# Second expert layer: the sync engine's weight loads held after the eighth unit until the first row tile has landed

## The chip, the cores and the metric

One core of a Trainium2 chip runs the whole program. The metric is the device time of one execution in microseconds (us); lower is better. Engines are named as in the profile: PE (TensorE, with its weight loads as PEld), DVE (VectorE), ACT (ScalarE), POOL (GpSimd) and SP (SyncE, which only issues DMAs and waits here). A name with a q behind it (SPq, ACTq, POOLq) is an instruction of that engine's sequencer.

## The reference, cut to what matters

Two transformer-like layers over x of shape 32 x 32 x 512 (1024 tokens, 512 wide), each with a cross attention, a self attention and a mixture of experts. The change touches only the last of the six stages, the second mixture of experts:

```python
scores = jnp.einsum('btd,ed->bte', x, gate_w)                  # 8 experts
topk_scores, topk_idx = jax.lax.top_k(scores, 2)               # 2 per token
topk_probs = jax.nn.softmax(topk_scores, axis=-1)
h12 = jnp.einsum('btd,ehd->bteh', x, w12)                      # hidden 2 x 1024
hidden = jax.nn.silu(h12[..., :1024]) * h12[..., 1024:]
expert_out = jnp.einsum('bteh,edh->bted', hidden, w3)
y = jnp.sum(total_probs[..., None] * expert_out, axis=-2)      # added to x
```

All of it is float32. The kernel splits each float32 operand into a high part (fp32r) and a low part and makes a product out of three matmuls (lines 140 to 142).

## The kernel before

The stages run one after another, with the parts AB, C, DE and F; C and F are the two mixtures of experts and share their code: `Plan` (from L1239), `routing` (from L1298) and `experts` (from L1485). In F there is no shared expert (`plan.shared` is 0), U = 8 units per expert, R = 12 slots for split weights, and 2 staging buffers.

**Routing.** The gate's products are ranked on DVE, and every token gets, for each of its 2 choices, a slot in an array of rows sorted by expert. Each expert's rows are padded to tiles of 128 rows; 23 tiles are worked on.

**Scatter.** At the head of `experts`, POOL issues 16 indirect DMAs (L1585, 8 token tiles by 2 choices), each of which writes 128 rows of 2064 bytes (512 features and 4 numbers) from on-chip memory to `e_sorted` in DRAM. They share one semaphore, `plan.s_scattered`.

**Weight units.** A unit is 128 hidden features of one expert: 768 KB, loaded by SP through `load_unit` (L1294, the DMA is L1296). The 64 units (8 ranks of experts by 8) are loaded in order. Units 0 to 11 each have a landing place of their own (`tail_F`), units 12 and 13 go to the staging buffers (`rest_F`), and from unit 14 on SP waits at L1568 until POOL has split the unit that lies in the buffer. So at the start nothing holds SP before unit 14: it issues 14 loads in a row. All of SP's loads go through one queue (q1), ACT's through another (q10), the scatters through q0.

**Splitting.** ACT makes the high part (L1628) and DVE the low part (L1712) of units 0 to 11; POOL does both (L1607, L1609) from unit 12 on, after PE has finished with the weights in the slot. ACT splits the first 6 units (`START`) before anything else; units 6 and 7, 8 and 9, 10 and 11 follow in pairs, in the first three steps of the first tile, each pair behind the step's silu (L1687).

**Rows.** After its sixth unit ACT calls `first_rows` (L1664): it waits for all 16 scatters and then issues the loads of row tiles 0 and 1 (L1631), 258 KB each, with the semaphores `s_rows[0]` and `s_rows[1]`. PE transposes a tile (L1845), ACT and DVE split it (L1636, L1783), and then PE starts the up products of the tile with the first pair of units (L140 to L142). Every later row tile is loaded two tiles ahead. A tile has 4 steps, each of two units: up products, silu on ACT (L1685), multiply on DVE (L1812), transposes (L1902), split (L1819, L1821), down products. ACT's instruction `ready` (L1662) tells PE that the units of a step are split.

**End.** The weighted result of each tile is stored to `e_y_scratch` (L1648, L1651); at last POOL gathers and adds the rows (L1552), and SP stores x.

The function that SP runs is the one the change is in:

Of the kernel before, what the change touches and what calls it, by code (L numbers as in the profile page):

```python
# [94 lines left out]
def build(nc, d, out):  # L95
    with ExitStack() as ctx:
# [5 lines left out]
        def sem(name):  # L102
            layer_sems.append(nc.alloc_semaphore(name=name))
            return layer_sems[-1]
# [1380 lines left out]
        def experts(tag, plan, w, to=None):  # L1485
# [3 lines left out]
            U, R, K, FIRST_TILES = plan.units, plan.slots, plan.choices, plan.shared  # L1489
# [21 lines left out]
            s_rows, s_stored = ([sem(f"{tag}_{n}{u}") for u in range(2)] for n in ("rows", "stored"))  # L1511
# [47 lines left out]
            with nc.Block() as block:  # L1559
                @block.sync  # L1560
                def _(eng):
                    eng.wait_ge(s_tables, 1)
                    for n in range(plan.preloaded, units):
                        r = n // U - plan.first
                        if n % U == 0 and r < E:
                            e = eng.value_load(plan.expert.bitcast(U32)[0:1, r:r + 1], min_val=0, max_val=E - 1)
                        if n >= R + STAGED:
                            eng.wait_ge(s_split, n - STAGED + 1)  # L1568
                        elif n >= R and n - R < plan.preloaded:
                            eng.wait_ge(s_split, n - R + 1)  # L1570
                        plan.load_unit(eng, w, n, e if r < E else E)
                    if to is not None:
                        s_out = sem("x_stored")
                        for half in range(2):
                            own = slice(half * NT // 2, (half + 1) * NT // 2)
                            for t in range(NT)[own]:
                                eng.wait_ge(s_got[t], 16 * K)
                            eng.dma_start(to[:, own, :], x[:, own, :]).then_inc(s_out, 16)
                        eng.wait_ge(s_out, 32)
# [783 lines left out]
        for part in ("AB", "C", "DE", "F"):  # L2363
            if not set(part) & set(d.get("stages", "ABCDEF")):
                continue
            with ExitStack() as stack:
# [3 lines left out]
                if part in ("C", "F"):  # L2370
# [3 lines left out]
                    plan = Plan(0 if part == "C" else 1)  # L2374
# [98 lines left out]
```

## Time and profile before

| what | value |
|---|---|
| median of 3 runs | 2039.45 us (2036.78 to 2045.35) |
| the profiled execution | 2039.55 us |
| its span, first to last instruction | 2037.7 us |
| PE busy | 1751.1 us, 86% |
| POOL busy | 816.6 us, 40% |
| DVE busy | 896.6 us, 44% |
| ACT busy | 602.4 us, 30% |
| mean granted clock of PE | 0.921 of full |
| 16 DMA engines, q1 (SP) / q0 (POOL) / q10 (ACT) | 27.3% / 5.4% / 5.4% of the span |

Part F's expert stage starts at about 1557 us in the span, when POOL issues its first scatter (1557.67 us), and ends with the span. The shares of the whole span say little of the place of the change; the rows below are from the stretch 1557 to 1640 us, from the steady stretch behind it, and from the same place in the first layer (part C, 480 to 540 us), where 32 scatters stand beside 9 unit loads.

### The profile page before, as it was taken

Reading aid. Unit: us, or ns where it says so; the run is one execution under the profiler, and the core shown is the slowest. Engines: PE = TensorE matmul, PEld = TensorE weight load, DVE = VectorE, ACT = ScalarE, POOL = GpSimd, SP = SyncE. Lnnn points to the kernel's source line nnn. Section 1 sums busy time; section 2 is a strip of 40 time slices with the busy share of each in tenths; the row PEclk is TensorE's granted clock in tenths of the full one; section 3 lists DMA queues with packets and bytes.
Section 4 is the critical chain, followed back from the end, with each engine's and each line's share of the span. In section 5 each row is a group of like instructions: output and inputs, shape, how many; then the busy total and the mean of one; then the engine's idle time right before and its main releaser. Section 6 shows DMA issues by size and latency. Waiting matters only on the chain. (4 is left out here: it accounts for less than half of the span.)

```text
span 2037.7 us, 38262 instructions
## 1 busy us (share of the span) xinstructions
PE 1751.1 (86%) x13882; PEld 1408.1 (69%) x13882; DVE 896.6 (44%) x1782; ACT 602.4 (30%) x1213; POOL 816.6 (40%) x542
## 2 busy tenths in 40 slices
PE   5785999883899997899999999968783598999999
PEld 4443777662687786788888888756562486878877
DVE  4545262447567844133333322345565433333332
ACT  3112151441233334233333343335353211111111
POOL 1001332104548985232333333222103099793922
PEclk8996999986899998999999999977896799999999
DMA  6692001853557796111111111010333455452534
GB/s 219 218 345 84 25 1 63 311 210 152 212 177 230 252 228 184 32 32 43 31 31 32 40 31 32 11 47 7 138 128 145 181 169 183 148 181 87 180 68 98
DMA packets 108938, 254.08 MB, mean 125 GB/s; under 512 B 9712, under 2 KB 26736, under 8 KB 108816
## 3 DMA queue, kind: packets, MB, share of 16 engines
q1 hardware_dynamic: 77472, 189.86, 27.3%
q0 software_dynamic: 10752, 25.34, 5.4%
q10 hardware_dynamic: 20592, 37.22, 5.4%
q8 instruction: 82, 1.34, 0.3%
q14 instruction: 40, 0.33, 0.1%
HBM read 182.24 MB, written 70.13 MB: 124 GB/s over the span
## 5 line engine op out<-in xcount | busy, mean ns | idle before, releaser
L140 PE MATMUL banks<-ra_DE 128*128 128x258 f32 (+2 forms) x912 | 318.4, 350 | 30.2 <-ACT fa_DE L2144 8.5
L141 PE MATMUL banks<-ra_DE 128*128 128x258 f32 (+2 forms) x912 | 308.3, 339 | 0.0
L142 PE MATMUL banks<-ra_DE 128*128 128x258 f32 (+2 forms) x912 | 307.7, 338 | 0.0
L140 PE MATMUL banks<-weights_F,rest_r_F 128*128 x552 | 229.6, 416 | 15.8 <-ACTq L1662 13.3
L140 PEld LDWEIGHTS banks<-ra_DE 128*128 128x128 f32 (+1 forms) x912 | 175.8, 193 | 62.6 <-ACT fa_DE L2144 14.8
L141 PE MATMUL banks<-weights_F,rest_r_F 128*128 x552 | 218.4, 396 | 0.0
L142 PE MATMUL banks<-weights_F,rest_r_F 128*128 x552 | 218.3, 395 | 0.0
L142 PEld LDWEIGHTS banks<-ra_DE 128*128 128x128 f32 (+1 forms) x912 | 176.1, 193 | 18.7
L141 PEld LDWEIGHTS banks<-ra_DE 128*128 128x128 f32 (+1 forms) x912 | 176.6, 194 | 15.7
L1609 POOL TENSOR_TENSOR weights_F<-rest_F,weights_F 128x1536 fp32r<-128x1536 f32 x52 | 182.1, 3502 | 4.2
L2111 POOL TENSOR_TENSOR fa_DE<-fa_DE 128x1028 f32<-128x1028 f32 x32 | 60.9, 1902 | 254.4 <-DVE fa_DE L2207 254.4
L2198 DVE TENSOR_TENSOR fa_DE<-banks,fa_DE 128x512 f32<-128x512 f32 x64 | 44.3, 692 | 229.9 <-PE banks L142 229.9
L140 PEld LDWEIGHTS banks<-weights_F,rest_r_F 128*128 128x128 f32 x552 | 105.5, 191 | 37.0 <-issue 18.5
L140 PE MATMUL banks<-weights_C,rest_r_C 128*128 (+1 forms) x298 | 126.6, 425 | 2.7 <-DVE rest_r_C L1821 2.0
L1685 ACT ACTIVATE rest_F<-banks 128x256 f32<-128x256 f32 x92 | 35.6, 387 | 309.2 <-PE banks L142 309.2
L142 PEld LDWEIGHTS banks<-weights_F,rest_r_F 128*128 128x128 f32 x552 | 105.1, 190 | 23.5
L141 PEld LDWEIGHTS banks<-weights_F,rest_r_F 128*128 128x128 f32 x552 | 106.0, 192 | 18.1
L142 PE MATMUL banks<-weights_C,rest_r_C 128*128 (+1 forms) x298 | 117.9, 396 | 0.0
L141 PE MATMUL banks<-weights_C,rest_r_C 128*128 (+1 forms) x298 | 117.5, 394 | 0.0
L1607 POOL CAST weights_F<-rest_F 128x1536 fp32r<-128x1536 f32 x52 | 76.4, 1469 | 98.0 <-PE banks L142 95.8
L2102 POOL TENSOR_TENSOR ra_DE<-fa_DE,ra_DE 128x1032 fp32r<-128x1032 f32 x32 | 77.3, 2416 | 89.4 <-ACT ra_DE L2136 89.4
L1819 DVE CAST rest_r_F<-banks 128x256 fp32r<-128x256 f32 x92 | 39.1, 425 | 150.2 <-PE banks L1902 150.2
(482 smaller groups left out, 3504.7 us busy)
## 6 DMA issues: line engine op xcount, KB each, us to landing
rest_F<-in_L_units SPq DMA_DIRECT2D x52, 768.0 KB, 4.2
rest_C<-in_L_units SPq DMA_DIRECT2D x28, 768.0 KB, 4.8
fa_DE<-in_ctxT SPq DMA_DIRECT2D x32, 514.0 KB, 4.0
e_sorted<-zeros_AB SPq DMA_DIRECT2D x1, 12220.0 KB, 36.8
rest_C<-e_sorted ACTq DMA_DIRECT2D x47, 260.0 KB, 5.0
e_y_scratch<-zeros_AB SPq DMA_DIRECT2D x1, 12032.0 KB, 67.7
e_y_scratch<-rest_C ACTq DMA_DIRECT2D x47, 256.0 KB, 4.8
tail_F<-in_L_units SPq DMA_DIRECT2D x12, 768.0 KB, 18.2
```

Of the source, the lines that this page charges most:

```text
L140: pe.matmul(psum, lh, rh, start=first, stop=False)
L141: pe.matmul(psum, lh, rl, start=False, stop=False)
L142: return pe.matmul(psum, ll, rh, start=False, stop=last)
L1607: pool.tensor_copy(hi, raw).then_inc(s_pair, 1)
L1609: pool.tensor_tensor(lo, raw, hi.bitcast(F32), ALU.subtract).then_inc(s_split, 1)
L1685: act.activation(sg, banks[:, HB + n % 2, :].rearrange("p (u k t) -> p u k t", u=2, k=2)[:, :, 0, :], ACT.Silu).then_inc(s_sg, 1)
L1819: dve.tensor_copy(hh_, turned).then_inc(s_hh, 1)
L2102: pool.tensor_tensor(cx[u][1], stg[u], cx[u][0].bitcast(F32), ALU.subtract).then_inc(s_cl, 1)
L2111: pool.tensor_tensor(pr[u][:, :, 0:S], pr[u][:, :, 0:S], rinv[:, u, :].unsqueeze(2).to_broadcast([P, DC, S]), ALU.mult).then_inc(s_pn, 1)
L2198: dve.tensor_tensor(v[u][:, k, :], banks[:, k, :], bvb, ALU.add).then_inc(s_v, 1)
```

## The change

Ahead of the load of unit 8, in the second layer alone, SP waits until the semaphore of row tile 0 has reached 16, that is, until the row load that ACT issues after the scatters has landed. Units 0 to 7 are issued as before; units 8 to 13 are issued behind the wait, and all later ones as before.

```diff
@@ -1568,6 +1568,9 @@
                             eng.wait_ge(s_split, n - STAGED + 1)
                         elif n >= R and n - R < plan.preloaded:
                             eng.wait_ge(s_split, n - R + 1)
+                        if not plan.shared and n == U:
+
+                            eng.wait_ge(s_rows[0], 16)
                         plan.load_unit(eng, w, n, e if r < E else E)
                     if to is not None:
                         s_out = sem("x_stored")
```

## Rows read from the trace of the kernel before

**Rows 1.** Chain of waits, 1575 to 1630 us: start us, us, what.
```profile
1578.54 11.23 DMA e_sorted<-rest_F
1589.85 6.48 DMA rest_F<-e_sorted
1596.37 1.13 PE banks L1845 x4
...
1598.98 0.79 PE banks L140
```

**Rows 2.** Busy time by stretch: length, PE, PEld, DVE, ACT, POOL, clock, DMA, GB/s.
```profile
1560.00:1590.00 30.00, 0.00 (x0) 0.00 (x0) 16.23 (x31) 8.89 (x6) 15.23 (x15) 0.50 1.00 389
1590.00:1600.00 10.00, 2.13 (x6) 1.55 (x7) 1.07 (x3) 0.60 (x1) 0.00 (x0) 0.50 1.01 410
1603.00:1604.00 1.00, 1.00 (x4) 0.51 (x2) 0.00 (x0) 0.00 (x0) 0.00 (x0) 0.81 0.00 0
```

**Rows 3.** The sync engine's issues on the timeline, then units 6 and 7 of L1296.
```profile
1560.13 8.27 SPq L1296 DMA_DIRECT2D tail_F<-in_L_units  x12
1568.60 7.76 SPq L1296 DMA_DIRECT2D rest_F<-in_L_units  x2
...
DMA to landing us min/median/max: 19.3/20.5/21.7
```

**Rows 4.** DMA view, 1558 to 1585.5 us: packets, MB, share of 16 engines.
```profile
q1 hardware_dynamic: 1156, 6.33, 60.9%
q0 software_dynamic: 1101, 3.69, 33.6%
```

**Rows 5.** DMA view, 1585.5 to 1590 us.
```profile
q1 hardware_dynamic: 240, 1.36, 72.4%
q0 software_dynamic: 179, 0.54, 29.7%
```

**Rows 6.** DMA view, first layer, 522 to 528 us: GB/s in 40 slices, then q0.
```profile
GB/s 444 416 416 333 444 416 361 388 361 388 444 444 333 416 361 333 361 416 444 416 333 388 361 305 444 416 416 416 361 361 361 305 416 444 305 139 56 28 28 55
...
q0 software_dynamic: 632, 2.08, 91.8%
```

**Rows 7.** DMA view, 1590 to 1596.4 us.
```profile
q1 hardware_dynamic: 431, 2.35, 88.4%
q10 hardware_dynamic: 175, 0.33, 13.5%
```

**Rows 8.** L1631 to landing: row tile 0; first layer's first two; then 1597 to 1640 us.
```profile
DMA to landing us min/median/max: 6.5/6.5/6.5
...
DMA to landing us min/median/max: 3.0/3.0/3.0
...
DMA to landing us min/median/max: 2.6/2.7/3.2
```

**Rows 9.** Timeline: DVE's last of units 0 to 5, then ACT's units 8 and 9.
```profile
1581.68 1.76 DVE L1712 TENSOR_TENSOR weights_F<-tail_F,weights_F 128x1536 fp32r<-128x1536 f32 x1 [1.34 <-ACT weights_F L1628]
...
1608.38 2.85 ACT L1628 ACTIVATE weights_F<-tail_F 128x1536 fp32r<-128x1536 f32 x2
```

**Rows 10.** DMA issues of the page (median to landing), then POOL's waits, 1600 to 2038 us.
```profile
rest_F<-in_L_units SPq DMA_DIRECT2D x52, 768.0 KB, 4.2
...
POOL weights_F L1607 <- PE banks L142: 95.8, 5, 49.9
...
POOL weights_F L1607 <- DMA rest_F<-in_L_units: 1.9, 3, 1.2
```

**Rows 11.** PE's waits, 1640 to 2038 us, then three stretches behind such waits.
```profile
PE banks L140 <- ACTq L1662: 12.5, 4, 5.3
...
1731.50:1738.30 6.80, 6.71 (x20) 5.33 (x21) 1.27 (x3) 0.39 (x1) 6.64 (x4) 0.63 0.46 138
...
1826.00:1833.00 7.00, 6.98 (x19) 5.52 (x20) 1.27 (x3) 0.39 (x1) 6.84 (x4) 0.57 0.51 155
...
1938.00:1945.00 7.00, 6.89 (x32) 5.70 (x33) 2.12 (x5) 0.39 (x1) 6.08 (x4) 1.00 0.64 84
```

## The prediction

> **What bounds the kernel now.** I read the page first and saw that its shares can't answer the question: the change sits in one place near 1560 us, so what counts is which wait ends last there. The chain of waits says it. The last scatter, issued at 1578.54, takes 11.23 us to its semaphore; then the load of row tile 0 takes 6.48 us; only then, at 1596.37, does PE transpose and at 1598.98 start its first product [rows 1]. In the busy time by stretch PE does nothing from 1560 to 1590 while the DMA engines are full (share 1.00 at 389 GB/s, then 1.01 at 410) [rows 2]. ACT and DVE are no part of it: the first six units are split by 1583.4 [rows 9], before the scatters are in. So the stage opens behind two transfers that are slow because the DMA engines are full, and anything that makes row tile 0 land sooner moves all that follows.
>
> What fills the engines? SP issues twelve units in 8.27 us from 1560.13 and two more behind them [rows 3], 14 x 0.786 MB = 11.0 MB; the sixteen scatters bring 4.2 MB. One queue works in order: units 6 and 7 were issued by 1564.4 and landed 19.3 and 21.7 us later, unit 7 at about 1586.1 [rows 3]. By 1585.5 SP's queue had moved 6.33 MB [rows 4], and eight units are 6.29 MB. So units 8 to 13 start moving only at about 1585.5. Until then the change cannot alter anything: the same eight units and the same scatters share the engines in the same way. This is the first thing to see, for the plain account (six units less, 4.72 MB at 410 GB/s, 11.5 us) is too large: most of those bytes now move behind or beside things that do not wait for them.
>
> **The change part by part.**
>
> *Tail of the scatters.* At 1585.5 they have moved 3.69 MB [rows 4]; 0.54 MB is left, which before shared the engines with unit 8 (1.36 MB on q1 in the same 4.5 us) [rows 5] and whose semaphore came at 1589.85, when ACT went on [rows 1], 4.35 us later. With q1 empty the nearest row is the first layer, where the unit loads ended while scatters were queued: q0 alone then moved at about 390 GB/s (2.08 MB, nearly all of it in the first 5.3 us, 35 of the 40 slices) [rows 6]. 0.54 MB at 390 GB/s is 1.4 us. From the last byte to the semaphore I add 0.8 us, an estimate (the shortest row load of 0.26 MB lands in 2.6 us [rows 8], of which 0.65 is transfer and the rest lies on both sides of it). 1585.5 + 1.4 + 0.8 = 1587.7, a gain of 2.1 us. Bounds: 0, if the scatters are paced by something other than q1, and 2.9, if the tail costs nothing (4.35 - 1.4). I take 2.1, since the first layer is the same situation.
>
> *Load of row tile 0.* Before 6.5 us, beside 2.35 MB of q1 against 0.33 MB of q10 [rows 7, 8]. With an empty q1 the nearest rows are the first layer's two first row loads, 3.0 us each, issued back to back as here, and the later single ones, median 2.7 [rows 8]. I take 3.0: a gain of 3.5 us, bounds 0 and 3.9 (6.5 - 2.6). Row tile 0 lands at 1587.7 + 3.0 = 1590.7 instead of 1596.3.
>
> A rule speaks against this term. The row shows q10 with an eighth of the bytes while q1 is backed up. The Trainium skill, "DMA: Bandwidth & Descriptors", section on queues, rings and completion order, has every DMA engine go round robin between its queues at packet granularity. By an equal share the row load would have taken only the time of its own bytes once more, 3.0 + 0.6 = 3.6 us, and taking the units away would save 0.6 there and 2.7 in all. The trace has 6.5, so equal byte shares are not what this load got.
>
> *The added wait.* It is one semaphore wait on SP. Queued behind it on SP: the issues of units 8 to 13, which before were done by 1576.4 [rows 3], and all later ones. No store and no row load is behind it, for ACT issues those, and the scatters are POOL's. The wait can't block its own release: ACT needs units 0 to 5 and the scatters for the row load, and these are ahead of it.
>
> Who waits for units 8 to 13? SP goes on at 1590.7. The first of them meets only the end of row tile 1's load; a unit alone takes 4.2 us [rows 10], and each further one 0.786 MB / 410 GB/s = 1.9 us. With 0.5 us for the row bytes: unit 8 at 1595.4, 9 at 1597.3, 10 at 1599.2, 11 at 1601.2, 12 at 1603.1, 13 at 1605.0. ACT takes units 8 and 9 at 1608.38 [rows 9], shifted by 5.6 at 1602.8: 7.4 us of cover for unit 8 and, 1.4 later, 7 for unit 9; the pair 10 and 11 is taken a step later still. POOL first takes unit 12 when PE is through with a slot: its last scatter is issued at 1578.54 [rows 1], and the 49.9 us that it then waits for PE [rows 10] end near 1629, near 1624 after the change: 20 us of cover. If the cover were gone, each us of lateness of unit 8 would cost up to one us, since the steps of the first tile follow each other in series. Price of the wait: 0. Bounds: 0, and 1 us should the six loads disturb the loads of later rows.
>
> *What is late next.* The opening is a chain of PE, ACT and DVE from row tile 0 on, in which units 6 to 11 are split at their steps; none of it depends on the clock of the wall but on its predecessor, so it moves as a block. Behind it POOL's long idle times end on PE (95.8 us in 5) and hardly on weight loads (1.9 us in 3) [rows 10]: POOL starts when PE leaves a slot, PE then waits for POOL in four places (12.5 us) [rows 11]. Both sides shift together, so nothing absorbs the gain.
>
> **Sum.** 2.1 + 3.5 = 5.6 us, 0.27%. The profiled execution took 2039.55 us (span 2037.7, 1.85 us around it), so 2033.95; against the median of 2039.45 it is 2033.85. I say 2033.9. Bounds of the terms: gain 0 to 6.8, less up to 1.
>
> **PE's clock** adds a spread. PE is at half level (0.50, 1.2 GHz) in the opening and comes to full in the stretch 1603 to 1604 (0.81) [rows 2], 4.4 us after its first product; the new start has the same work ahead of it, and I let it move along. But of the stalls for POOL some are followed by low clock and some not: 0.63 in 6.8 us and 0.57 in 7.0 us at two restarts, 1.00 at another [rows 11]. Low time is (1 - 0.63) x 2 x 6.8 = 5.0 us and 6.0 us, and half of it is lost: 2.5 and 3.0 us. The Trainium skill, "TensorE: Matmul & The Clock Gate", part 1 on the clock gate, calls the activity window free-running; if so, a shift of 5.6 us can redraw which of the stalls falls.
>
> **The rivals.**
>
> *Only half of it comes.* The row load stays slow for another reason than q1 (it reads rows just written), gain 2.1, 2037.3; or the scatters are paced by themselves, gain 3.5, 2035.9. For it: the rates rest on another layer. Against: that layer shows both relieved. The rule of equal shares would give 2036.8 and belongs here. Chance 0.15.
>
> *The clock goes well:* both low restarts stay at full level, 5.5 us more: 2028.4. Chance 0.08.
>
> *The clock goes badly:* the two other restarts of the four fall as well, 2 x 3.0 = 6 us, which eats the gain: 2039.9. Chance 0.08.
>
> *Slower through late units.* The held loads come too late for ACT's conversion of unit 8 in the second step, and PE, which waits for the split, idles again; it decides from unit 8 landing past 1602.8, and costs more than it brings past 1608.4. At the wait of the unit 6 before, 19.3 us to landing, it would land at 1610.0 and lose 7.2: 2041.1. For it: loads did take 20 us in this stage. Against: these had up to 11 MB queued with them, the new ones 5. Chance 0.03.
>
> *It does nothing:* the wait is passed too early, or some other traffic fills the gap: 2039.5. The semaphore is new in this stage and row tile 0's is its first count, which speaks against. Chance 0.04.
>
> **How the numbers follow.** The forecast has 0.62, with a range of its own of 2031.5 to 2037. Range for 8 in 10: from the good clock, 2028.5, to the bad one, 2040. About 0.5% (10.2 us) is what a measurement of this kernel can tell from no change. Faster than that needs the good clock and a little more, 0.05; slower needs late units in a form that I can't derive, 0.03; within it 0.92.
>
> **What would show it.** In the changed trace: SP's ninth load issued near 1591 and not by 1566; the last scatter landed near 1587.7 (11.2 to 9.1 us); row load at 3.0 us; PE's first product near 1593.4; ACT at L1628 without a wait for its seventh to twelfth unit; POOL's first L1607 5.6 us earlier. The forecast is wrong if row tile 0 lands after 1593, if ACT waits for unit 8, or if the shift at the first product is not found again at the end other than by stretches of low clock.

## The result and the profile after

| | before | after |
|---|---|---|
| median | 2041.39 us (20 runs) | 2036.45 us (20 runs) |
| ratio to before, 95% interval | 1 | 0.9977, 0.9966 to 0.9988 |
| span of the profiled execution | 2037.7 us | 2033.9 us |
| SP's first load of the stage | 1560.13 | 1563.04 |
| last scatter's semaphore after that load | 29.72 us | 27.64 us |
| load of row tile 0 | 6.48 us | 2.63 us |
| PE's first transpose after that load ("the stretch") | 36.24 us | 30.31 us |
| from this transpose to the end of the span | 441.3 us | 440.55 us |

The ratio is 4.7 us of 2041 (2.4 to 6.9); 5.6 us were forecast. It lies inside 0.5%, but clear of 1. In microseconds 2033.9 were forecast and 2036.45 measured; 1.9 of these 2.55 us are the kernel before, whose median was 2039.45 over 3 runs and is 2041.39 over 20. One of these 20 is a slow run of 3978 us, which the ratio leaves out.

In a single execution the stage starts where the noise of the 1560 us ahead of it puts it (2.9 us later in this one), so everything below is counted from SP's first load (POOL's first scatter is issued 2.5 us ahead of it in all ten kernels). SP's issues on the timeline show the wait in place: eight loads, then nothing until 1593.47, just after the row load landed.

```profile
1563.04 4.61 SPq L1296 DMA_DIRECT2D tail_F<-in_L_units  x8
...
1593.47 2.13 SPq L1296 DMA_DIRECT2D tail_F<-in_L_units  x4
...
1595.80 0.86 SPq L1296 DMA_DIRECT2D rest_F<-in_L_units  x2
```

The chain of waits of the changed kernel (start us, us, what) answers to [rows 1]. The two transfers that open the stage are both shorter. The last scatter's 6.15 us have to be read with care: POOL issued it at 1584.44, 21.4 us after SP's first load, where before it was 18.4; what counts is when it is in, 1590.68, which is 27.64 us after the first load instead of 29.72.

```profile
1584.44 6.15 DMA e_sorted<-rest_F
1590.68 2.63 DMA rest_F<-e_sorted
1593.35 1.13 PE banks L1848 x4
...
1595.95 0.79 PE banks L140
```

The DMA view of the last 2.4 us ahead of the row load (1588.3 to 1590.7; packets, MB, share) has SP's queue empty, one packet, and the scatters alone; in [rows 5] the same place had 1.36 MB of q1 beside them.

```profile
q0 software_dynamic: 149, 0.47, 48.3%
q1 hardware_dynamic: 1, 0.00, 0.0%
```

And ACT's timeline behind it: the conversions of units 6 to 11 follow each silu at once, no wait for a DMA stands in brackets ahead of them. ACT reaches units 8 and 9 at 1605.83, 12.5 us after the transpose; before, [rows 9], it was 12.0.

```profile
1601.48 0.38 ACT L1688 ACTIVATE rest_F<-banks 128x256 f32<-128x256 f32 x1 [6.38 <-PE banks L142]
1601.76 2.85 ACT L1631 ACTIVATE weights_F<-tail_F 128x1536 fp32r<-128x1536 f32 x2
1605.55 0.39 ACT L1688 ACTIVATE rest_F<-banks 128x256 f32<-128x256 f32 x1 [0.94 <-PE banks L142]
1605.83 2.85 ACT L1631 ACTIVATE weights_F<-tail_F 128x1536 fp32r<-128x1536 f32 x2
```

### The profile page after: what moved, and what is told of

It reads as the page before. It is cut to its first block and busy times, and to the rows that moved or that the text cites. A ratio compares the mean times of both kernels' runs of the same rounds, so it can differ in the third digit from the quotient of the medians.

```text
span 2033.9 us, 38262 instructions
## 1 busy us (share of the span) xinstructions
PE 1756.4 (86%) x13882; PEld 1409.0 (69%) x13882; DVE 904.3 (44%) x1782; ACT 601.5 (30%) x1213; POOL 817.5 (40%) x542
## 3 DMA queue, kind: packets, MB, share of 16 engines
q1 hardware_dynamic: 77472, 189.86, 27.5%
## 5 line engine op out<-in xcount | busy, mean ns | idle before, releaser
L140 PE MATMUL banks<-ra_DE 128*128 128x258 f32 (+2 forms) x912 | 321.5, 353 | 30.0 <-ACT fa_DE L2147 8.4
L141 PE MATMUL banks<-ra_DE 128*128 128x258 f32 (+2 forms) x912 | 311.5, 342 | 0.0
L142 PE MATMUL banks<-ra_DE 128*128 128x258 f32 (+2 forms) x912 | 311.1, 342 | 0.0
L140 PE MATMUL banks<-weights_F,rest_r_F 128*128 x552 | 229.0, 415 | 15.0 <-ACTq L1665 12.5
L140 PEld LDWEIGHTS banks<-ra_DE 128*128 128x128 f32 (+1 forms) x912 | 177.2, 195 | 62.7 <-ACT fa_DE L2147 14.1
L140 PEld LDWEIGHTS banks<-weights_F,rest_r_F 128*128 128x128 f32 x552 | 105.5, 191 | 36.9 <-issue 18.5
L140 PE MATMUL banks<-weights_C,rest_r_C 128*128 (+1 forms) x298 | 126.9, 426 | 3.2 <-DVE rest_r_C L1824 2.0
```

The source lines that it names most:

```text
L140: pe.matmul(psum, lh, rh, start=first, stop=False)
L141: pe.matmul(psum, lh, rl, start=False, stop=False)
L142: return pe.matmul(psum, ll, rh, start=False, stop=last)
```

## Experiments

Theory A: SP's queue works in order and the DMA engines are full, so what stands in that queue ahead of the scatters' end and of the row load sets both, and only that. Rivals: every unit held brings its share (B); any unit load in flight slows the row load (C); the scatters drain at a pace of their own (D); and, on why the row load is slow, E against F below. All columns but the last are from one profiled execution each. "Scatters in" is the moment at which row tile 0's load is issued, in all but the last row within 0.1 us of the last scatter's semaphore; in the last row POOL issues it 0.6 us after the semaphore, which came at 30.10.

| kernel | scatters in | row load | stretch | transpose to end | ratio to before (95%) |
|---|---|---|---|---|---|
| before | 29.72 | 6.48 | 36.24 | 441.3 | 1 |
| after (hold from 8) | 27.64 | 2.63 | 30.31 | 440.55 | 0.9977 (0.9966 to 0.9988) |
| hold from 12 | 29.77 | 5.48 | 35.29 | 438.9 | 1.0008 (0.9989 to 1.0028) |
| hold from 10 | 29.82 | 2.72 | 32.59 | 439.9 | 0.9988 (0.9970 to 1.0005) |
| hold from 8 to the scatters | 27.88 | 4.37 | 32.29 | 442.6 | 0.9978 (0.9961 to 0.9995) |
| hold from 6 | 24.32 | 2.63 | 27.00 | 442.5 | 0.9958 (0.9936 to 0.9980) |
| hold from 4, START 4 | 22.88 | 2.80 | 25.72 | 439.9 | 0.9956 (0.9941 to 0.9971) |
| hold from 8, START 8 | 27.68 | 2.76 | 30.48 | 439.8 | 0.9977 (0.9962 to 0.9992) |
| hold from 8 to PE's second step | 27.48 | 2.65 | 30.18 | 443.3 | 1.0015 (1.0002 to 1.0029) |
| before, rows 0 and 1 loaded by POOL | 30.70 | 6.32 | 37.06 | 437.2 | 1.0001 (0.9984 to 1.0018) |

**Which units matter: the hold moved to 12 and to 10.**

```diff
-                        if not plan.shared and n == U:
+                        if not plan.shared and n == 12:
```

> Only units 12 and 13 are held until row tile 0. Theory A: scatters land at 29.7 us as before, SP's queue is backed up until 34.6, the row load still takes 5.5 to 6.5 us: stretch 35 to 36.2, ratio 0.9995 to 1. Rival B (each held unit brings the same): a third of the gain, stretch 34.2, ratio 0.999.

The chain of waits of that kernel:

```profile
1585.77 7.37 DMA e_sorted<-rest_F
1593.22 5.48 DMA rest_F<-e_sorted
1598.74 1.13 PE banks L1848 x4
```

The scatters are in as before and the row load is only 1.0 us shorter: holding a third of the units brought 1.0 us of the stretch and no gain in time. Why so little shows in the DMA views of the first 3.4 us behind the issue of the row load, first of the kernel before, then of this one. Neither has a row of q10, so no packet of the row load moves, and SP's queue moves the same in both:

```profile
q1 hardware_dynamic: 264, 1.43, 100.4%
```

```profile
q1 hardware_dynamic: 268, 1.45, 102.1%
```

Yet the queues were not equally long. By the time of the issue SP's queue had moved 7.64 MB of its 14 units before and 7.75 MB of 12 units here, so 3.4 MB were queued in the one and 1.7 MB in the other. The row load didn't wait for all that SP had queued, but for 1.4 to 1.5 MB of it, about two units, and shared the engines with the rest. What sets this amount no run shows.

```diff
-                        if not plan.shared and n == U:
+                        if not plan.shared and n == 10:
```

> Only units 10 to 13 are held until row tile 0. Theory A (order in the queue decides): units 8 and 9 still stand beside the last scatters, so these land 29.7 us after SP's first load as before; SP's queue is empty at 30.5, so the row load takes 3 to 4 us instead of 6.5: stretch 33 to 34 against 36.2, ratio 0.9985. Rival B (each held unit brings the same share): four of six units, stretch 32.3, ratio 0.998, with the last scatter earlier too.

```profile
1585.54 10.00 DMA e_sorted<-rest_F
1595.62 2.72 DMA rest_F<-e_sorted
1598.39 1.13 PE banks L1848 x4
```

Here the two terms of the prediction come apart. The scatters' semaphore stays at 29.82 us, as units 8 and 9 stand beside the last of them; the row load is at 2.72 us, since the queue has all but run dry: 7.68 of 7.86 MB had moved at its issue. Its term alone is 3.76 us (6.48 - 2.72), the stretch 3.65 us shorter. The times stand in the same order, though this kernel's interval still holds 1. A holds on where each part comes from, and was a little too cautious on the row load; of B, the stretch (32.3 expected, 32.59 measured) fits, but the earlier scatters that it wants did not come, and hold from 12 gave 1.0 us where it wants 2.0.

**Must the queue be empty while the row load runs?** SP waits only for the scatters, so its loads start together with ACT's row load.

```diff
-                            eng.wait_ge(s_rows[0], 16)
+                            eng.wait_ge(plan.s_scattered, 16 * K * NT)
```

> SP holds unit 8 only until all 16 scatters have landed, not until row tile 0 has. From SP's first load to PE's first transpose it is 36.2 us before and 30.3 us after the change. Theory A (the row load is slow only behind a backlog on SP's queue; units issued together with it find the engines idle, as it does): row load 2.6 to 3.3 us, stretch 30.3 to 31, ratio to before 0.9975. Rival C (any unit load in flight slows the row load to its 6.5 us): stretch 34, ratio 0.999.

```profile
1584.03 8.06 DMA e_sorted<-rest_F
1592.17 4.37 DMA rest_F<-e_sorted
1596.58 1.13 PE banks L1848 x4
```

Neither: 4.37 us, between the two. The loads that start with it cost it 1.7 us, less than half of the 3.85 us that the backlog costs; A's 2.6 to 3.3 was wrong, and so was C's 6.5. The first packet tells the two apart. Here it moves 1.0 us after the issue, as with empty engines, and the load then takes 3.4 us beside the new units; in the kernel before it moves only after 3.4 us and the load then takes 3.1. So units that start together with the load slow its transfer, and a queue that was already backed up holds back its start as well. The interval of the time can't tell this version from the change, in whose favour the stretch speaks by 2.0 us.

**Who waits behind the backlog?** In the kernel before, with nothing held, POOL issues the loads of row tiles 0 and 1 on its own queue; PE and DVE wait on semaphores of their own for these two.

```diff
                     eng.wait_ge(s_tables, 2)
+                    if not plan.shared:
+                        eng.wait_ge(plan.s_scattered, 16 * K * NT)
+                        for j in range(2):
+                            pool.dma_start(xt[j], plan.sorted[j * P:(j + 1) * P, :]).then_inc(s_first[j], 16)
                     eng.wait_ge(s_split, R)
...
                     if not plan.shared:
-                        first_rows()
                         rows_high(0)
```

> The kernel before, no hold at all, but the loads of row tiles 0 and 1 are issued by POOL on its software queue (q0) instead of by ACT (q10), at the same moment. Before, the row load's first packet moved 3.4 us after its issue and it landed at 6.5; with an idle SP queue these were 0.9 and 2.6. Theory E (what a load issued by ACT waits for is shared by the two hardware queues and backed up by SP's loads; POOL's queue doesn't pass there): first packet within 1.5 to 2 us as for a scatter, load lands in 4 to 5 us, stretch 34 to 35, ratio 0.999. Theory F (every queue waits its turn in the DMA engines behind SP's backlog): first packet at 3.4 or later, load 6.5 or more, stretch 36.2 or more, ratio 1.0.

Two DMA views of that kernel (packets, MB, share of 16 engines), the first of the 3.7 us behind POOL's issue at 1597.33, where q0 has no row at all, the second of the whole time to the landing at 1603.65:

```profile
q1 hardware_dynamic: 286, 1.56, 101.4%
```

```profile
q1 hardware_dynamic: 409, 2.24, 85.1%
q0 software_dynamic: 118, 0.42, 16.5%
```

For 3.7 us not a packet of the row loads moves, in another queue and issued in another way; then, in the last 2.7 us, they move 0.42 MB against 0.68 MB of SP's. E's first packet within 2 us did not come. F's first packet at 3.4 us or later did, while its landing at 6.5 us or more was missed by 0.2. So the row load first waits out work that the DMA engines already have, from POOL's queue as from ACT's. How soon a plain load of POOL's moves on empty engines was not measured; the first scatter of the stage, also POOL's, moved its first packet 1.65 us after its issue. This is also what the prediction's reading of an eighth of the bytes missed: it averaged over 3.4 us in which the row load moved nothing and 3 us in which it had about a quarter of the bytes (0.32 MB against 0.93 MB of SP's).

**Fewer units ahead: the hold moved to 6.**

```diff
-                        if not plan.shared and n == U:
+                        if not plan.shared and n == 6:
```

> The wait for row tile 0 stands ahead of unit 6 in place of unit 8. Theory A (SP's queue works in order, so two units less end its traffic 6 us sooner; then the scatters are bound by POOL's issues, the last 18.4 us after SP's first load, plus 2.7 us): last scatter landed at 21 to 23 us, stretch to PE's transpose 24 to 26 us, 10 to 12 us less than before, ratio 0.994 to 0.995. Rival D (the scatters drain at their own pace of about 1.7 us each once they have fallen behind): last scatter at 27 us, stretch 30, ratio 0.9975. ACT waits for no unit in either.

```profile
1588.34 4.51 DMA e_sorted<-rest_F
1592.93 2.63 DMA rest_F<-e_sorted
1595.61 1.13 PE banks L1848 x4
```

The stretch is 27.0 us (SP's first load was at 1568.61), another 3.3 us less than with the change, and the time is lower by 0.0019 in the ratio, less than the intervals can tell apart. Both theories missed: A wanted the scatters in by 21 to 23 us and a stretch of 24 to 26, D 27 and 30, and 24.3 and 27.0 were measured. D's fixed pace falls with the scatters that came in 3.3 us earlier than with the change. For A, I had counted from POOL's last issue and left out what was queued by then. The DMA view from the end of SP's traffic at 1588.1 to 1592.2 has it: 1.41 MB of scatters, the work of more than five of them, still to move after the sixth unit.

```profile
q0 software_dynamic: 438, 1.41, 90.8%
q1 hardware_dynamic: 1, 0.00, 0.0%
```

So with six units (4.7 MB) and the scatters (4.2 MB) the stage still waits for bytes at the end, not for POOL.

**Four units ahead.** The hold is at 4, and ACT and DVE split only 4 units ahead of the rows, since the fifth is behind the hold.

```diff
-            START = U if plan.shared else 6
+            START = U if plan.shared else 4
...
-                        if not plan.shared and n == U:
+                        if not plan.shared and n == 4:
```

> SP holds from unit 4 on until row tile 0 has landed, and ACT and DVE split only 4 units ahead of the rows (START 4), so one more step of the first tile has a pair of units to split. With the hold from unit 6 the last scatter landed 24.3 us after SP's first load, because six scatters were left when SP's queue ran dry and drained at 0.75 us each. Theory A: with 4 units the queue is dry at 13.6 us, the backlog is gone before POOL's last issue at 17.5 to 18.4, the last scatter lands at 20.5 to 21.3, stretch to PE's transpose 23.5 to 24.5 (27.0 with the hold from 6); the extra split costs 1 to 1.5 us of it in the first tile; ratio to before 0.994 to 0.995. Rival D (q0 drains by itself at its own pace): last scatter still at 24, stretch 27, ratio 0.9965.

```profile
1578.93 3.02 DMA e_sorted<-rest_F
1582.04 2.80 DMA rest_F<-e_sorted
1584.88 1.13 PE banks L1848 x4
```

Now the last scatter takes 3.02 us from its issue, the shortest of the study: POOL's issues are the bound, and the last of them comes 19.8 us after SP's first load (1578.93 against 1559.16), not at 18.4. The scatters are in at 22.9 us, where 20.5 to 21.3 were expected. The stretch is 25.7 us, 1.2 more than the upper end of what I expected, and 1.3 less than with the hold from 6. The extra split takes it back: PE's fifth step starts its silu 29.0 us after the transpose against 28.4, the sixth 34.1 against 32.7, 1.4 us later. Both versions stand at 0.996, clear of the kernel before, and neither is better than the other by what was measured. Against the change their intervals overlap, so that they beat it is what the stretches say (30.3 against 27.0 and 25.7 us) and the times alone don't show.

**Eight units split ahead.**

```diff
-            START = U if plan.shared else 6
+            START = U if plan.shared else 8
```

> The changed kernel with 8 in place of 6 units split ahead of the rows (START 8). ACT has nothing to do while it waits for the scatters; unit 7 lands at 26 us in the stretch and its split ends at 27.5, the scatters are in at 27.6. Theory A (the conversions of the first tile are on the chain, those ahead of the row load are not): stretch stays 30.3 to 30.8, one step of the first tile gets 1 to 1.4 us shorter, ratio to before 0.9971. Rival (units 6 and 7 delay the row load): stretch 32 or more, ratio 0.998.

The row load is issued at 27.68 us as with the change, and from the fifth silu on they come 0.9 us earlier (27.5 us after the transpose against 28.4), of which 0.15 us stood already at the fourth: the conversion does lie on the chain, with 0.7 us of the 3.4 that DVE takes for a pair, less than the 1 to 1.4 expected. The ratio, 0.9977, is the change's own; so small a thing is below what it can show.

**What if the held loads come too late?**

```diff
-                            eng.wait_ge(s_rows[0], 16)
+                            eng.wait_ge(s_h, 2)
```

> SP holds unit 8 until PE has finished the up products of the second step (12 us later than the change does), which is just before ACT wants the unit. Theory A (no cover left: lateness costs one to one): unit 8 lands 4.3 us after its issue, ACT waits about 4 us for it and 1 more for unit 9, tile 0 ends 4 to 5 us later, ratio to before 0.9995 to 1.000 where the change has 0.9977. Rival (the splits have slack on DVE and PE): less than 2 us of it arrive at the end of tile 0. Row load and scatters as with the change, stretch 30.3.

The timeline of ACT in that kernel: the conversions of units 8 and 9 each wait for their DMA, 4.32 and 0.38 us.

```profile
1608.16 0.39 ACT L1688 ACTIVATE rest_F<-banks 128x256 f32<-128x256 f32 x1 [0.92 <-PE banks L142]
1612.86 1.48 ACT L1631 ACTIVATE weights_F<-tail_F 128x1536 fp32r<-128x1536 f32 x1 [4.32 <-DMA tail_F<-in_L_units]
1614.72 1.49 ACT L1631 ACTIVATE weights_F<-tail_F 128x1536 fp32r<-128x1536 f32 x1 [0.38 <-DMA tail_F<-in_L_units]
...
1621.01 0.39 ACT L1688 ACTIVATE rest_F<-banks 128x256 f32<-128x256 f32 x1 [4.32 <-PE banks L142]
```

ACT gives its `ready` for the third step only behind these conversions, so PE, whose weights for that step had long been split, stood idle for 5.13 us (L140 at 1615.06, waiting for ACT's L1665). Towards the end of that time its granted clock fell to half level, and the up products of the step ran at it; in the changed kernel the clock was at full level in this step. Busy time by stretch (length, PE, PEld, DVE, ACT, POOL, clock, DMA, GB/s):

```profile
1616.00:1621.00 5.00, 5.00 (x14) 3.85 (x13) 3.80 (x5) 0.69 (x2) 0.00 (x0) 0.50 1.01 415
1621.00:1622.00 1.00, 1.00 (x5) 0.77 (x5) 1.00 (x2) 0.99 (x2) 0.00 (x0) 0.91 0.81 332
```

The third silu comes at 25.0 us after the transpose instead of 17.6. Of these 7.4 us, 5.4 are PE's later start (19.1 us after the transpose instead of 13.7) and 2.0 are its products up to that silu, 5.9 us at half level instead of 3.9. At the fifth silu 6.3 us are left (34.6 against 28.4), and as many when POOL begins (39.8 against 33.6). So 4.7 us of waiting on ACT became 6.3 us for the stage, and the extra is of the size of PE's clock. The ratio, 1.0015, lies above both expectations; it is 0.0038 over the change's, 7.8 us, and the kernel is a little slower than before. So the mechanism of the rival with late units is real, and the change stays clear of it by starting these loads 12 us sooner.

## Why the prediction was right

*The bound.* Right. The stage opened behind the scatters and the row load, and the time that came back is theirs.

*Units 0 to 7 as before.* Right: SP's queue moved its eight units in the same 25 us, and all kernels with a hold at 8 or later have the same pace up to there.

*Tail of the scatters, 2.1 us forecast:* 2.08 measured (29.72 to 27.64), and nothing where units 8 and 9 were left in (hold from 10). Its two parts held as well: from the last packet of SP's queue to the last of the scatters it was 1.4 us, as forecast, and from there to the issue of the row load 0.6 us where the estimate was 0.8. That POOL issued the last one 3 us later in this execution changed nothing: in the four kernels with unit 8 held and ACT's `START` at 6 or 8 that last issue lay between 19.7 and 21.4 us, and the scatters were in at 27.5 to 27.9, in no order of it. For that reason the sign that I named, 9.1 us from the last issue, did not show: it was 6.15.

*Row load, 3.5 us forecast:* 3.85 measured, 2.63 us instead of 3.0. The rule of equal shares, with its 0.6 us, falls: the load's first packet came 1.0 us after its issue instead of 3.4, and that alone is 2.5 us. The prediction had the effect and its size from the first layer's rows, but not this cause.

*The wait's own price, 0:* right. Unit 8 was asked for 12.4 us after SP went on, and its load took 4.3 us, so the cover was 8 us; 7.4 were forecast.

*The shift arrives at the end:* nearly. Of the 5.93 us in the stretch 0.43 are lost at once: PE's clock was at half level for 5.3 us after the first product instead of 4.4 (in the rows by stretch it is at 0.50 until 1601 and at 0.85 in the next us), so the first silu comes 8.13 us after the transpose, not 7.70.

```profile
1600.00:1601.00 1.00, 1.00 (x4) 0.62 (x2) 0.00 (x0) 0.00 (x0) 0.00 (x0) 0.50 1.04 416
1601.00:1602.00 1.00, 0.44 (x2) 0.00 (x0) 0.11 (x1) 0.52 (x2) 0.00 (x0) 0.85 1.02 422
```

The rest of the stage was 1.2 us shorter. The restarts behind the stalls for POOL are the likely place, as forecast in kind. Before, two of them fell to half level (0.63 and 0.57 in [rows 11]), together for 13.7 us, part of it while PE still waited; after the change three fell, for 10.1 us together. PE also waited a little less for ACT's `ready` in the steady stretch, 11.7 us against 12.5. How the 1.2 us divide between the two is open. Two of the three restarts:

```profile
1690.00:1697.00 7.00, 7.00 (x27) 5.54 (x27) 1.63 (x4) 0.38 (x1) 6.84 (x4) 0.76 0.57 185
...
1822.00:1829.00 7.00, 5.66 (x19) 4.58 (x20) 1.27 (x3) 0.39 (x1) 6.92 (x4) 0.76 0.36 114
```

This was not tried by an experiment; but the time from the transpose to the end went from 437.2 to 443.3 us over the ten executions, where only two kernels have a cause for more, the hold to the second step and START 4, so a single execution says nothing of an effect below 3 us. Sum of the two profiled executions: +2.91 (later start) - 5.93 + 0.43 - 1.2 = -3.8 us, their difference in span.

*Rivals.* "Only half" falls with the terms above; "late units" did not occur, though it exists; "does nothing" falls with SP's ninth load at 1593.47. Nothing in the runs speaks for the good or the bad clock as a whole.

## What to carry to other kernels

When a stage opens behind a small transfer, count what is queued on the DMA engines at the moment of its issue. Here a backlog held back its first packet from either of two other queues, by as long as 1.4 to 1.6 MB took to move; the rest of the backlog, and loads issued together with it, shared the engines with it and cost it less (1.7 us for the latter). Hold prefetches that are not needed yet behind a semaphore of the transfer that is, early enough in the order to matter (holding from unit 12 brought no gain in time; from 6 the stretch shrank by 9.2 us instead of 5.9, though the two times overlap), and check the time at which their first user asks; here a start 12 us ahead of that was enough, and a start at that moment too late.

## What the runs showed that was not expected

- A load issued while another queue is backed up moved nothing for 3.4 us (ACT's, before and with the hold from 12) or 3.7 us (POOL's), and then shared. The wait was the same with 3.4 MB queued as with 1.7 MB. On idle engines the first packet moved after 1.0 us, and 258 KB landed in 2.63 us.
- Lateness of one operand cost more than itself: 4.7 us of waiting on ACT became 6.3 us for the stage, as PE, idle for 5.1 us, took up its work at half clock.
- POOL's issue of the sixteen scatters took 22.2 us from the first to the last with only four units loaded beside them, 20.9 us in the kernel before: fewer units did not make it faster.
